# Routed experts computed on gathered pages of token-expert pairs, in three phases, instead of densely inside one pipelined loop

**Profile.** One profiled execution on the slowest core, in us unless ns is written; L12 is line 12 of the kernel. 1 busy time (PEld: TensorE's weight loads), 2 busy tenths in 40 slices (PEclk: granted clock), 3 DMA queues, 4 the chain that ended last, 5 costly groups with the idle time before them and its releaser, 6 DMA issues.

```text
span 1791.3 us, 31228 instructions
## 1 busy us (share of the span) xinstructions
PE 1607.1 (90%) x9308; PEld 801.4 (45%) x9308; DVE 1543.5 (86%) x3468; ACT 1281.2 (72%) x2570; POOL 1150.4 (64%) x1068
## 2 busy tenths in 40 slices
PE   4498989999999889998999999998999989999797
PEld 3243434444444443544444444444535434444344
DVE  4788888998899878998889988999889998998665
ACT  3566677876788667885778767886678867886574
POOL 0256566776677666776667766776667776677544
PEclk9999999999999999999999999999999999999865
DMA  5110000000000000000000000000000000000000
GB/s 194 53 48 18 1 6 1 1 2 7 7 1 2 1 9 7 2 1 1 13 1 2 1 5 9 1 1 1 7 1 2 1 1 7 1 1 1 7 1 6
DMA packets 12078, 19.38 MB, mean 11 GB/s; under 512 B 640, under 2 KB 8832, under 8 KB 11776
## 3 DMA queue, kind: packets, MB, share of 16 engines
q1 hardware_dynamic: 11904, 17.32, 3.1%
HBM read 15.22 MB, written 2.10 MB: 10 GB/s over the span
## 4 chain that ended last, share of the span: by engine, by line
POOL 32%; issue 26%; DVE 17%; PE 15%; ACT 5%; POOLq 4%; DVEq 1%; DMA 0%; ACTq 0%
POOL hh L1200 21%; POOL pS L1247 9%; DVE tb L1141 6%; DVE tb L1158 4%; DVE sm L1131 2%; POOLq L1210 2%; POOLq L1208 2%; DVE pS L1090 1%; PE zp L586 1%; DVEq L918 1%; PE zp L588 1%; PE zp L587 1%; PE yp L586 1%; PE gp L604 1%; PE yp L588 1%
## 5 line engine op out<-in xcount | busy, mean ns | idle before, releaser
L1200 POOL TENSOR_TENSOR hh<-tb,hh 128x512 f16<-128x512 f32 (+1 forms) x648 | 758.4, 1172 | 439.0 <-ACT hh L852 427.9
L852 ACT ACTIVATE hh<-tb 128x512 f16<-128x512 f32 (+1 forms) x648 | 406.8, 628 | 245.5 <-DVE tb L1141 221.8
L1158 DVE SCALAR_TENSOR_TENSOR tb<-tb,zp 128x512 f32<-128x512 f32 (+1 forms) x648 | 440.1, 679 | 89.9 <-ACT tb L863 86.3
L863 ACT ACTIVATE tb<-zp 128x512 f32<-128x512 f32 (+1 forms) x648 | 383.4, 592 | 154.8 <-PE zp L588 144.3
L1141 DVE TENSOR_TENSOR tb<-gp,tb 128x512 f32<-128x512 f32 x640 | 432.9, 676 | 18.7 <-issue 6.9
L1247 POOL TENSOR_TENSOR pS<-pT,pS 128x512 f16<-128x512 f32 x256 | 297.9, 1164 | 100.6 <-DVE pS L1090 100.6
L604 PE MATMUL gp<-cT,pc 80*128 80x512 f16 x640 | 246.3, 385 | 29.1 <-DVE tb L1141 27.9
L586 PE MATMUL yp<-hh,wdn 128*128 128x512 f16 x640 | 244.9, 383 | 14.9 <-POOL hh L1200 14.8
L586 PE MATMUL zp<-x2S,wup 128*128 128x512 f16 x640 | 247.3, 386 | 4.8 <-DVE tb L1158 2.9
L1090 DVE CAST pS<-pT 128x512 f16<-128x512 f32 x256 | 249.4, 974 | 2.3 <-ACT pT L844 2.3
L587 PE MATMUL zp<-x2S,wup 128*128 128x512 f16 x640 | 244.3, 382 | 0.0
(11 more groups left out here) (167 smaller groups left out, 1783.1 us busy)
## 6 DMA issues: line engine op xcount, KB each, us to landing
rows<-in_up SPq DMA_DIRECT2D x10, 512.0 KB, 3.6
rows<-in_down SPq DMA_DIRECT2D x10, 512.0 KB, 3.6
xin<-in_x SPq DMA_DIRECT2D x8, 256.0 KB, 2.8
out_y<-rows SPq DMA_DIRECT2D x8, 256.0 KB, 2.3
pb<-in_b SPq DMA_DIRECT2D x1, 1061.0 KB, 8.8
pc<-in_c SPq DMA_DIRECT2D x1, 672.0 KB, 6.7
pa<-in_a SPq DMA_DIRECT2D x1, 519.0 KB, 3.8
qk<-in_d SPq DMA_DIRECT2D x1, 320.0 KB, 5.5
```

What stands on the lines that cost most here:

```text
L852: act.activation(hh[0:n, j % 3, 0, :], tb[0:n, j % 3, :], ACT.Copy).then_inc(s_hr, 1)
L863: act.activation(tb[0:n, s % 3, :], zp[0:n, (par + s) % 2, :], ACT.Tanh, scale=0.5 / WS).then_inc(s_t, 1)
L1158: dve.scalar_tensor_tensor(tb[0:n, s % 3, :], tb[0:n, s % 3, :], 1.0, zp[0:n, (par + s) % 2, :], ALU.add, ALU.mult).then_inc(s_u, 1)
L1200: pool.tensor_tensor(hh[0:n, j % 3, 1, :], tb[0:n, j % 3, :], hh[0:n, j % 3, 0, :], ALU.subtract).then_inc(s_hl, 1)
```

**Old kernel.**

- time, median of 3 runs: 1796.55 us (1790.98 to 1798.25)
- profiled execution: its span: 1791.3 us
- TensorE busy: 1607.1 us (90%)
- VectorE busy: 1543.5 us (86%)
- ScalarE busy: 1281.2 us (72%)
- GpSimd busy: 1150.4 us (64%)
- busy share of the DMA engines after the first 135 us: under 10%

**Task.**

```python
x = L0_attn_hidden_states                      # (8, 512, 128)
x = x + linear_attention(_layernorm(x))        # 32-wide, causal, with a memory
x = x + experts(_layernorm(x))
x = x + banded_attention(_layernorm(x))        # 16 heads of 8, band of +-64 tokens
x = x + fourier_layer(_layernorm(x))           # fft, one 128x128 product, inverse fft, bias

# experts: NUM_EXPERTS = 160, TOP_K = 8, HIDDEN = 128, INTER = 64
probs = jax.nn.sigmoid(x @ router_w.T + expert_bias[None, :])
top_w, top_idx = jax.lax.top_k(probs, TOP_K)
top_w = top_w / (jnp.sum(top_w, axis=-1, keepdims=True) + 1e-09) * ROUTED_SCALE
combine = zeros((T, NUM_EXPERTS)).at[arange(T)[:, None], top_idx].set(top_w)
h1 = jax.nn.silu(jnp.einsum('th,eih->eti', x, w_gate))
routed = jnp.einsum('eti,ehi->th', h1 * combine.T[:, :, None], w_down)
shared = jax.nn.silu(x @ w_gate_shared.T) @ w_down_shared.T
```

**Patch.** The file is written anew around three phases with a barrier of all engines after the first and the second. In the first, linear attention, routing and the shared expert are computed for the batches in turn, two overlapped (a batch every 10 slots, 20 slots deep), the expert weights are split, and every token's normalized row (256 float16 values: high and low half) is written to DRAM 8 times, once for each of its experts, into pages of 128 rows that belong to one expert. This takes 256 indirect transfers of 128 rows. In the second, 416 pages (52 groups of 8) are read back and computed with the weights of each page's expert, whose place in SBUF comes from a register. In the third, each token's 8 result rows are gathered (256 more indirect transfers), weighted and summed, and the banded attention and the Fourier layer run batch by batch. The first four blocks of the diff show the dense expert code that goes, the rest the main parts that come.

```diff
-            def three_passes(acc, w, v, start, stop):
-                pe.matmul(acc, w(0), v(0), start=start, stop=False)
-                pe.matmul(acc, w(0), v(1), start=False, stop=False)
-                return pe.matmul(acc, w(1), v(0), start=False, stop=stop)
...
-                g, u = j // PPG, j % PPG
-                pe.matmul(gp[:, j % 2, :], spread[0:2 * GE, u * P:(u + 1) * P], cT[0:2 * GE, par, g, :],
-                          start=True, stop=True).then_inc(s_g, 1)
...
-            def gated(i, j):
-                dve.wait_ge(s_u, NJ * i + j + 1)
-                if j < NP:
-                    dve.wait_ge(s_g, NP * i + j + 1)
-                    dve.tensor_tensor(tb[:, j % 3, :], gp[:, j % 2, :], tb[:, j % 3, :], ALU.mult).then_inc(s_h, 1)
...
-            def rest(i, j):
-                n = P if j < NP else INTER
-                pool.wait_ge(s_hr, NJ * i + j + 1)
-                pool.tensor_tensor(hh[0:n, j % 3, 1, :], tb[0:n, j % 3, :], hh[0:n, j % 3, 0, :],
-                                   ALU.subtract).then_inc(s_hl, 1)
...
+GP = 8
+NGRP = 52
+NPAGE = GP * NGRP
+assert NPAGE >= (NB * SEQ * TOPK + NE * (P - 1)) // P
+WEX = 2 * INTER + 2 * H
...
+STEP = 10
+SLOTS_A = STEP * (NB - 1) + INDEX + 1
...
+def active(slot):
+    return [(b, slot - STEP * b) for b in range(NB) if 0 <= slot - STEP * b <= INDEX]
...
+    xs = nc.dram_tensor("moe_in", (NPAGE * P, 2 * H), F16).ap()
+    ys = nc.dram_tensor("moe_out", (NPAGE * P, H), F32).ap()
...
+            for g in range(NGRP + 3):
+                if g < NGRP:
+                    if g >= 3:
+                        sp.wait_ge(f_xT, 2 * (g - 2))
+                    sp.dma_start(xin[:, g % 3], xs_pages[g]).then_inc(l_xin[g % 3], 16)
+                if g >= 3:
+                    sp.wait_ge(s_yo, 2 * (g - 2))
+                    sp.dma_start(ys_pages[g - 3], yo[:, (g - 3) % 3]).then_inc(l_ys[g % 3], 16)
...
+            def page_transposes(g):
+                pe.wait_ge(l_xin[g % 3], 16 * (g // 3 + 1))
+                for k, s_x in enumerate((s_xhi, s_xlo)):
+                    if g >= 1:
+                        pe.wait_ge(s_x, g)
+                    for q in range(GP):
+                        last = pe.transpose(xt_bank(k)[:, q * P:(q + 1) * P], xin[:, g % 3, q, k * H:(k + 1) * H],
+                                            h["ident"])
+                    last.then_inc(f_xT, 1)
+            def expert(at, lo, n):
+                return w[:, bass.ds(at + lo, n)]
+            def up_products(g, at):
+                pe.wait_ge(s_xhi, g + 1)
+                pe.wait_ge(s_xlo, g + 1)
+                if g >= 2:
+                    pe.wait_ge(s_uz, g - 1)
+                for q in range(GP):
+                    dst = z_bank(g)[:, q * INTER:(q + 1) * INTER]
+                    hi, lo = (xTb[:, g % 2, k, q * P:(q + 1) * P] for k in range(2))
+                    pe.matmul(dst, hi, expert(at[q], 0, INTER), start=True, stop=False)
+                    pe.matmul(dst, hi, expert(at[q], INTER, INTER), start=False, stop=False)
+                    last = pe.matmul(dst, lo, expert(at[q], 0, INTER), start=False, stop=True)
+                last.then_inc(f_up, 1)
+            def hidden_transposes(g):
+                pe.wait_ge(s_hhi, g + 1)
+                pe.wait_ge(s_hlo, g + 1)
+                if g >= 2:
+                    pe.wait_ge(s_hT, g - 1)
+                for q in range(GP):
+                    last = pe.transpose(hT_bank(g)[:, q * P:(q + 1) * P], hh[:, g % 2, q, :], h["ident"])
+                last.then_inc(f_hT, 1)
+            def down_products(g, at):
+                pe.wait_ge(s_hT, g + 1)
+                for k in range(2):
+                    if g >= 1:
+                        pe.wait_ge(s_yo, 2 * g - 1 + k)
+                    for q in range(4):
+                        page = 4 * k + q
+                        dst, src = y_bank(k)[:, q * P:(q + 1) * P], hT[:, g % 2, page * P:(page + 1) * P]
+                        pe.matmul(dst, src, expert(at[page], 2 * INTER, H), start=True, stop=False)
+                        last = pe.matmul(dst, src, expert(at[page], 2 * INTER + H, H), start=False, stop=True)
+                    last.then_inc(f_dn, 1)
+            where = {}
+            for n in range(NGRP + 2):
+                if n >= 2:
+                    hidden_transposes(n - 2)
+                if n < NGRP:
+                    page_transposes(n)
+                if 1 <= n <= NGRP:
+                    where[n - 1] = [v for k in range(2) for v in nc.values_load_multi_w_load_instructions(
+                        tab[0:1, GP * (n - 1) + 4 * k:GP * (n - 1) + 4 * k + 4], engines=[nc.tensor.engine],
+                        skip_runtime_bounds_check_because="an expert's number of at most 159, times its columns")[1]]
+                    up_products(n - 1, where[n - 1])
+                if n >= 2:
+                    down_products(n - 2, where.pop(n - 2))
+            pe.drain().then_inc(s_end_b, 1)
+            pe.wait_ge(s_end_b, ENGINES)
...
+            for n in range(NGRP + 2):
+                if n < NGRP:
+                    act.wait_ge(f_xT, 2 * n + 1)
+                    if n >= 2:
+                        act.wait_ge(f_up, n - 1)
+                    act.activation(xTb[:, n % 2, 0, :], xt_bank(0), ACT.Copy).then_inc(s_xhi, 1)
+                if 1 <= n <= NGRP:
+                    g = n - 1
+                    act.wait_ge(f_up, g + 1)
+                    if g >= 2:
+                        act.wait_ge(s_uz, g - 1)
+                    act.activation(tz[:, g % 2, :], z_bank(g), ACT.Tanh, scale=0.5 / WS).then_inc(s_tz, 1)
+                    act.wait_ge(s_uz, g + 1)
+                    if g >= 2:
+                        act.wait_ge(f_hT, g - 1)
+                    act.activation(hh[:, g % 2, :, 0:INTER], uz[:, g % 2, :].rearrange("p (q e) -> p q e", q=GP),
+                                   ACT.Copy, scale=1.0 / WS).then_inc(s_hhi, 1)
+                if n >= 2:
+                    g = n - 2
+                    for k in range(2):
+                        act.wait_ge(f_dn, 2 * g + k + 1)
+                        if g >= 3 and k == 0:
+                            act.wait_ge(l_ys[g % 3], 16 * (g // 3))
+                        act.activation(yo[:, g % 3, 4 * k:4 * k + 4, :].rearrange("p q e -> p (q e)"), y_bank(k),
+                                       ACT.Copy).then_inc(s_yo, 1)
+            act.drain().then_inc(s_end_b, 1)
+            act.wait_ge(s_end_b, ENGINES)
...
+                if s == ADDRESS:
+                    r = two_banks(b, 0)
+                    v, e = by_two(step_v[p]), by_two(late_v[p][:, :, :])
+                    dve.tensor_tensor(e, r, over_tiles(limit[:, :]), ALU.is_le)
+                    link(dve.tensor_tensor(v, r, over_tiles(b_val[:, :]), ALU.add))
+                    link(dve.tensor_tensor(e, e, over_tiles(step_d[:, :]), ALU.mult))
+                    link(dve.tensor_tensor(v, v, e, ALU.add))
+                    dve.tensor_tensor(v, v, by_two(sel[p][:, :, :]), ALU.mult).then_inc(s_addr, 1)
+                    dve.wait_ge(s_addr, b + 1)
+                    for t in range(NT):
+                        last = dve.max(addr8[p][:, t, :], step_v[p][:, t, :])
+                    link(last)
+                if s == INDEX:
+                    link(dve.tensor_copy(addr_i[p][:, :, :], addr8[p][:, :, :]))
+                    dve.tensor_scalar(idxall[:, b], addr_i[p][:, :, :], 8, None,
+                                      ALU.logical_shift_right).then_inc(s_idx, 1)
+                    link(dve.tensor_scalar(e_addr[p][:, :, :], addr_i[p][:, :, :], 255, None, ALU.bitwise_and))
+                    m = match[p][:, :, :, :]
+                    link(dve.tensor_tensor(m, e_addr[p][:, :, :].unsqueeze(3).to_broadcast([P, NT, TOPK, TOPK]),
+                                           e_top[p][:, :, :].unsqueeze(2).to_broadcast([P, NT, TOPK, TOPK]),
+                                           ALU.is_equal))
+                    link(dve.tensor_tensor(m, m, prob[p][:, :, :].unsqueeze(2).to_broadcast([P, NT, TOPK, TOPK]),
+                                           ALU.mult))
+                    dve.tensor_reduce(gall[:, b], m, AX.X, ALU.add)
...
+            for n in range(NGRP + 2):
+                if n < NGRP:
+                    dve.wait_ge(f_xT, 2 * n + 2)
+                    if n >= 2:
+                        dve.wait_ge(f_up, n - 1)
+                    dve.tensor_copy(xTb[:, n % 2, 1, :], xt_bank(1)).then_inc(s_xlo, 1)
+                if 1 <= n <= NGRP:
+                    g = n - 1
+                    dve.wait_ge(s_tz, g + 1)
+                    if g >= 2:
+                        dve.wait_ge(s_hlo, g - 1)
+                    dve.scalar_tensor_tensor(uz[:, g % 2, :], tz[:, g % 2, :], 1.0, z_bank(g), ALU.add,
+                                             ALU.mult).then_inc(s_uz, 1)
+                    dve.wait_ge(s_hhi, g + 1)
```

(271 more changed lines are left out.)

1364 lines of the change are left out of this document (598 added, 766 removed).

**Predicted.** The prediction took three phases, with work laid bare that the expert loop had hidden, to set the time: 440 us for the first, 600 us for the second and 1000 us for the third sum to 2040 us, range 1750 to 2330.

**Effect.** The edit cost 44.9% of the run time.

The kernel takes 2603.11 us (2601.71 to 2603.96, 4 runs) against 1794.55 us before, a ratio of 1.449 with a 95% interval of 1.4459 to 1.4521. The forecast was 2040 us, 1750 to 2330: the direction held, the size did not.

A forecast was written before the change was run, and what follows sets the result against it.

The forecast's parts named there:

- The second phase, forecast at 600 us: Expert products on pages: 52 groups of 8 pages at about 11.5 us a group, 600 us.
- TensorE's part, the register loads and handoffs: Second phase, a group: 64 matmuls and transposes of about 0.08 us, 5 us, plus loads and handoffs, within about 11.5 us.
- A chain of engines of 11.5 us per eight pages: Second phase: up products, tanh, two VectorE passes, one on ScalarE, a copy and down products each wait for the one before.
- a price per 512 columns: Second phase: 0.63 to 0.68 us per 512 columns, used to price the chain of a group.
- The third phase, forecast at 1000 us: Eight batches of 120 us with gathers and weighted sums, 960 us, plus 40 us for first gathers and setup.
- the back of a batch: Third phase: about 100 us alone at the lower granted clock; eight in a row with little overlap, about 800 us.
- their 37 us a batch: Third phase: 32 gathers a batch, each assumed to hold GpSimd about as long as a subtraction; about half fits into gaps.
- 20 us left over with the sums: Third phase: unhidden gathers and weighted sums raise a batch from about 100 us to 120 us.
- GpSimd's subtraction: Third phase: 1.16 us each, said to pace already the 32 units of a batch.
- The first phase, forecast at 440 us: Linear attention, routing and scatters: 50 us a batch and 40 us of ends, 440 us.
- The chain of routing: First phase: routing 25 us, with linear attention, ranks and addresses a chain of about 90 us a batch, two overlapped.
- lays bare: Whole kernel: taking the dense expert products away exposes the work that had been hidden in the expert loop.

**Why the prediction had the direction right and the size wrong.**

The main cause of the slowdown is the three instructions of TensorE's sequencer, a fused register operation of 173 ns (151 ns on L506), an assertion of 18 ns and a fused operation of 37 ns, that stand before four of the five products of every page when no range is stated for the place. With the range stated at the register load and no other edit, one operation of 42 ns (L506) or 46 ns is left before each of these four, and the kernel took 2059.87 us instead of 2603.11: 543 of the 806 us that it had lost against 1796.7 us. The second cause is the gathers of the last phase, issued on GpSimd in bursts of eight: without those of seven batches it took 2389.46 us, 214 us less. Register addresses as such, with their loads, cost 46 us (2059.87 us against 2014.05 us with the weights at fixed places). The three prices add up: 2603.1 - 543.2 - 45.8 - 213.7 = 1800.4 us, and the kernel with fixed places and without those gathers took 1802.54 us.

- **The second phase, forecast at 600 us, took 1042.** The failed step is "TensorE's part, the register loads and handoffs" in the sum for a group of eight pages: it priced a product by its matmul, about 0.08 us, and gave the register address no cost beyond its load. A `down` product at a new place took 0.41 to 0.42 us, since a fused register operation of 173 ns, an assertion of 18 ns and a second fused operation of 37 ns stood in line before its weight load, with a gap of 0.05 to 0.06 us behind each. With the range stated one operation of 46 ns was left and products came about 0.12 us apart. Eight pages then took 9.4 us instead of 20.
- **The other part of that step was too dear.** A chain of engines of 11.5 us per eight pages was forecast; with the range stated it was 9.4 us, and with fixed places 8.7 us. One reason is in the trace: the copy of 1024 float16 columns on VectorE took 0.68 us, as long as a pass over 512 columns of float32 (L1025, 0.69 us on the mean), where the forecast had a price per 512 columns. The gain from this hid part of the loss from the sequencer's instructions.
- **The third phase, forecast at 1000 us, took 1104.** The prediction had seen that the back of a batch, alone, takes about 100 us and that the gathers compete for GpSimd; it took half of their 37 us a batch as hidden in gaps, 20 us left over with the sums. A gather held GpSimd 0.94 us and the next followed 0.30 us later, 40 us a batch and so close to what was assumed; but they come eight in a row, and 30.8 of the 40 us showed (136.6 us a batch against 105.8 without them). The mechanism was right, the term was too small. One premise was misread: GpSimd's subtraction did not pace the attention units before. In the last batch of the kernel before, from 1716.5 to 1772.0 us, TensorE was busy for 53.8 of 55.5 us, GpSimd for 36.8. It came to pace them when the bursts stood between the subtractions. That a gather holds GpSimd itself is in the trace: 256 of them, 0.96 us each on the mean, stand on GpSimd's own row.
- **The first phase, forecast at 440 us, took 456.** The chain of routing, two batches overlapped, was read rightly.
- **Phases in a row were not the reason.** The prediction's argument that the change "lays bare" what the expert loop had hidden was true, but it was paid for by the dense work that went: with fixed places and without the gathers of seven batches, the phases took 456, 456 and 888 us, together as much as the loop that computed every expert for every token. That is so although TensorE's granted clock was 0.61 there and 0.97 before; how much time the lower clock takes in these phases is not shown by any run.
- **The forecast came near to a kernel that it had not meant.** With the range stated the kernel came out at 2060 us, near the forecast of 2040, by errors that cancel: 500 us for the second phase instead of 600, 1101 for the third instead of 1000. That is luck.

**What to carry to other kernels.**

When operands are addressed by registers, state the range of the value where it is loaded and count the sequencer instructions per matmul in the program: here three stood before a product without the range and one with it, and the difference was 543 us. In the profile it looked like a stretch of short products with idle time before each (0.32 us before a weight load of 0.10 us), released by "issue" and no semaphore. Where an engine that sits in a pipeline also issues transfers, look at what a burst of them stops: here eight gathers in a row stopped the subtractions for 10 us. Spreading them over the gaps of GpSimd, one at a time, was not tried here, and what it would give back is not shown. Less arithmetic did not mean less time here: one twelfth of the token-expert pairs (416 pages of 128 against 4096 tokens times 160 experts) in small pieces cost, in the fastest variant run here, what the dense loop cost with everything else inside it.

**What the runs showed of the hardware that was not expected.**

A register-addressed matmul with a single fused address operation of 46 ns ahead of it left hardly a gap: at a granted clock of 0.50 its weight loads came 0.12 us apart, where transposes at fixed places came 0.11 us apart. Without a stated range the instructions ahead of it take 173 + 18 + 37 = 228 ns by themselves, and the same products came 0.42 us apart: the other 0.2 us are gaps, 59 ns behind the long operation, 59 ns behind the assertion, 49 ns between the short operation and the weight load, and 29 ns from the start of the weight load before to the first of the three. A product with the assertion alone came 0.10 us after the one before it, so an assertion by itself was not what cost.

The granted clock of the second phase was 0.54 without a stated range, 0.71 with the range declared, where nothing but instructions of the sequencer had changed, and 0.69 with fixed places. These are means over stretches at different levels: in the group shown of the run with the range declared it was 0.50 from 702.61 to 707.08 us and 0.95 from 708.43 to 712.03 us; in the kernel before it was 1.00 from 1000 to 1100 us. The figure alone does not tell the length of a phase: the first phase, which is the same in the kernel after and in the run without the later gathers, had 0.57 in the one and 0.66 in the other, and took 456 and 458 us.
